# Two heads in the 32 rows of a row group, the first layer's tanh on four rows, and new orders on all engines, in a four-layer conditioned transformer

## The chip, the cores and the metric

One Trainium2 chip, all 8 cores (two dies of four). Each core takes 4 of the 32 sequences and holds all weights; the cores exchange nothing. The metric is the device time in microseconds of the slowest core.

## The reference, cut to what matters

Four transformer layers run one after the other on x (32 sequences x 128 tokens x 144 features, float32); 16 heads of 9 features. Six rows of modulation per sequence come from a conditioning vector c. Layer 0:

```python
mod = silu(c) @ ada_w.T + ada_b
shift_msa, scale_msa, gate_msa, shift_mlp, scale_mlp, gate_mlp = jnp.split(mod, 6, axis=-1)
gate_msa, gate_mlp = jnp.tanh(gate_msa), jnp.tanh(gate_mlp)      # in layer 0 alone
h = modulate(rmsnorm(x, g1, D), scale_msa, shift_msa)
q, k, v = heads(h @ qkv_w.T + qkv_b)
q, k = rmsnorm(q, qg, 9) * 9 ** -0.5, rmsnorm(k, kg, 9)          # in layer 0 alone
o = softmax(q @ k.T) @ v
x = x + gate_msa * (o @ proj_w.T + proj_b)
h2 = modulate(rmsnorm(x, g2, D), scale_mlp, shift_mlp)
x = x + gate_mlp * (gelu(h2 @ fc1_w.T + fc1_b) @ fc2_w.T + fc2_b)
```

Layers 1 to 3 use a layer norm, no tanh and no norm of heads. The last layer reshapes its heads without a transpose, so one of its "heads" mixes tokens; the kernel calls that flow "t" and the other one "a".

## The kernel before

**Tiling.** Every tile has 128 partitions, one per token or per feature. A core works in 8 groups g = 0..7: layer g // 2, two sequences each (b = 0, 1). N is g + 1, P is g - 1. Eight banks of PSUM (128 x 512 float32) are all in use: four hold scores (`S_bank`), four (`E_bank`) are shared by everything else after the table `BANK` (L81 on); `take` waits until the last user of a bank is done.

**A group on TensorE.** `flip_rows` turns the normed rows, `queries_keys_values` (L1181, L1182) makes q, k and v. ScalarE (`pad_heads`, L530), or VectorE in layer 0 (`scale_heads`, L871), spreads the 9 features of each head into `qk_pad`: 32 columns per head, so 512 columns for the queries and 512 for the keys of a sequence. `turn_heads` (L1193) turns them in 4 + 4 transposes of 128 x 128. ScalarE copies the queries out of PSUM (`queries`, L574) and VectorE the keys (`keys`, L878). `scores` (L1219) multiplies them in 16 matmuls of 32 rows: chunk c of 4 in one of 4 row groups j. VectorE takes the maxima (`maxima_of`, L904) into `max_pad`, `flip_max` (L1229) turns them, `shift_queries` (L914) subtracts them from four of the query's 32 rows, which meet a one in the keys. `shifted_scores` (L1241), ScalarE's `exponentials` (L584), `weighted_values` (L1256), `copy_o` (ScalarE, L592), `o_to_tokens` (L1264), `divide` (VectorE, L923 and L925), `flip_o` (L1271, L1272), `copy_oT` (ScalarE, L602 and L604), `project` (L1281, L1282), `residual` (VectorE), then `up` (L1295, L1296), `gelus` (ScalarE, L617) and `down` (L1309). `turn`, `turn_values` and `mixed_values` belong to flow "t".

**Order.** The order on each engine is a list of calls written out by hand: a start and then a loop over g with four branches (g = 0, N in flow "a", N in flow "t", the last group), interleaving group g with the start of N. Each engine runs its list strictly in order, with semaphores between engines. `keep_at_work(n)` and `hold(i, n)` put n transposes of the identity on TensorE whose results nobody reads.

**Start.** SyncE issues the loads of c, of the ada weights and of `w_h` (`load_ada`, `load_main`). ScalarE issues x of groups 0 and 1 and the gains g1, g2, qg, kg (`load_x`, `load_gains`, L448 and L450), then makes exp(-c) (`c_exps`, L465), from which VectorE makes silu(c) (`silus`, L764 to L771). `shifts_of(0)` (L1142, L1143) makes the first shifts and scales, VectorE's `picks` (L776) scales the gains when both have landed, `keep_mods(0)` uses them, `modulated(0, 0)` follows.

**Gates.** `rows_of(0, 0)` makes 4 rows of gates of layer 0, `keep_rows(0, 0)` copies them, SyncE sends them through DRAM to all 128 partitions, and `bend_gates` (L482) takes the tanh of 128 x 576 twice. It stands in ScalarE's list of g = 0 behind `guess_roots(N, 0)` (L515, L518: a Ln and an Exp).

**Tables.** `first_use` (L493) is a one-column activation that makes ScalarE load the table of exp or gelu ahead of its use.

Of the kernel before, what the change touches and what calls it, by code (L numbers as in the profile page):

```python
# [19 lines left out]
GB = 2  # L20
# [17 lines left out]

ROWS = 32
CH = 4  # L40
PADDED = HEADS * ROWS
MAX_ROW, FIRST = 0, CH
ONE_HOT = FIRST + HD
SAME = TOK // HEADS
assert ONE_HOT + SAME <= ROWS
# [64 lines left out]
def blocks_kernel(nc, t, out):  # L110
    ctx = ExitStack()
    with ctx:
# [3 lines left out]
        def ps(name):  # L116
# [39 lines left out]
        qk_pad = [sb(f"qk_pad{b}", [128, 2, PADDED]) for b in range(GB)]  # L156
# [7 lines left out]
        chunk_of = sb("chunk_of", [128, CH])  # L164

        v_aug = [[sb(f"v_aug{i}{b}", [128, HEADS // 2 * V_PAIR]) for b in range(GB)] for i in range(2)]
        max_pad = [sb(f"max_pad{b}", [128, TOK]) for b in range(GB)]
# [31 lines left out]
            "maxes", "pads_clear", "log_table", "c_exp", "silu", "shifts_done", "rows_done", "rows_kept", "mods_kept",  # L199
            "gates_bent", "gates_in0", "gates_in1", "gates_in2", "gates_in3", "gates_out0", "gates_out1", "gates_out2",  # L200
# [35 lines left out]

        def by_head(tile):

            return tile[:, :].rearrange("p (c h t) -> p h c t", c=CH, t=SAME)
# [24 lines left out]
        def _(eng):  # L264
# [4 lines left out]
            def load_ada(l, part=0):  # L269
                cols = slice(0, 6 * DIM) if l else (slice(0, 2 * DIM), slice(2 * DIM, 6 * DIM))[part]  # L270
                done = setup["ada_rest" if part else f"ada{l}"]
                eng.dma_start(w_ada_rem[l][:, cols], t[f"ada{l}"][128:DIM + 1, cols]).then_inc(done, 16)
                eng.dma_start(w_ada[l][:, cols], t[f"ada{l}"][0:128, cols]).then_inc(done, 16)

            def load_main(l, part):
# [5 lines left out]
                done = setup[("w_main", "w_up")[part] + str(l)]  # L281
                eng.dma_start(w_h_rem[l][0:REM + 1, cols], t[f"h_w{l}"][128:DIM + 1, cols]).then_inc(done, 16)
                eng.dma_start(w_h[l][:, cols], t[f"h_w{l}"][0:128, cols]).then_inc(done, 16)
# [69 lines left out]
        def _(eng):  # L353
# [31 lines left out]
            def mixes():  # L385
# [5 lines left out]
                for b in range(GB):  # L391
                    for s in range(2):
# [5 lines left out]
                    eng.tensor_copy(units[:, :, MAX_ROW:MAX_ROW + CH],  # L398
                                    chunk_of[:, :].rearrange("p (o n) -> p o n", o=1).broadcast_to([128, HEADS, CH]))\
# [40 lines left out]
        def _(eng):  # L440
# [11 lines left out]
            def clear_pads():  # L452
                eng.wait_ge(setup["tables"], 1)
                for b in range(GB):
                    eng.activation(qk_pad[b][:, :, :].rearrange("p s n -> p (s n)"),
                                   table_use[:, 0:1].broadcast_to([128, 2 * PADDED]), ACT.Copy).then_inc(setup["pads_clear"], 1)

            def clear_maxima():
                for b in range(GB):
                    eng.activation(max_pad[b][:, :], table_use[:, 0:1].broadcast_to([128, TOK]), ACT.Copy)\  # L460
# [7 lines left out]
            def keep_rows(l, part):  # L468
# [4 lines left out]
                else:  # L473
                    to = mod_rows[:, 0, :].rearrange("s (w k n) -> s w k n", w=2, k=3)[:, :, 2, :]
                    eng.activation(to, bank_of("RW00")[0:SEQS, 0:2 * DIM].rearrange("s (w n) -> s w n", w=2), ACT.Copy)\
                       .then_inc(setup["rows_kept"], 1)

            def bend_gates():

                eng.wait_ge(setup["gates_in0"], 16)  # L480
                for at in range(0, SEQS, GB):
                    eng.activation(gates[:, 0, at:at + GB, :], gates[:, 0, at:at + GB, :], ACT.Tanh)\  # L482
                       .then_inc(setup["gates_bent"], 1)
# [36 lines left out]
            def pad_heads(g, b):  # L520
# [5 lines left out]
                for s in range(2):  # L526
                    src = bank_of(f"QKV{b}")[:, s * DIM:(s + 1) * DIM]
                    if flow_of(g) == "a":
                        to = qk_pad[b][:, s, :].rearrange("p (m a r) -> p a m r", m=8, a=2)[:, :, :, FIRST:FIRST + HD]
                        eng.activation(to, src.rearrange("p (d a m) -> p a m d", a=2, m=8), ACT.Copy)\  # L530
# [38 lines left out]
            def queries(g, b):  # L569
# [4 lines left out]
                eng.activation(qT[b][:, :], bank_of(f"XQ{b}")[:, :], ACT.Copy).then_inc(S[f"qT_ready{b}"], 1)  # L574
# [50 lines left out]
            eng.activation(table_use[:, 1:2], table_use[:, 0:1], ACT.Ln, bias=1.0).then_inc(setup["log_table"], 1)  # L625
            modulated(0, 0)
            square_heads(0, 0)
            values(0, 0)
            square_heads(0, 1)
            values(0, 1)  # L630
            guess_roots(0, 0)
            guess_roots(0, 1)
            clear_maxima()
# [3 lines left out]
            first_use("exp_table", 0, ACT.Exp)  # L637
            for g in range(NG):
                P, N = g - 1, g + 1
                if g == 0:  # L640
# [25 lines left out]
                    copy_oT(g, 1)  # L666
                    keep_rows(3, 0)
                    modulated(g, 1)
# [4 lines left out]
                elif flow_is(N, "a"):  # L673
# [20 lines left out]
                    queries(N, 1)  # L694
                    first_use("gelu_table", g, GELU[layer_of(g)])
                    gelus(g, 0)
                    gelus(g, 1)
                elif ok(N):
# [9 lines left out]
                    values(N, 0)  # L708
                    copy_oT(g, 0)
                    exponentials(g, 1, (1,))  # L710
# [811 lines left out]
```

## Time and profile before

| | us |
|---|---|
| median of 3 runs | 263.65 (263.47 to 263.86) |
| the profiled execution: its time | 262.19 |
| the profiled execution: span of its slowest core (core 7) | 260.6 |
| spans of the 8 cores | 256.8 to 260.6 |
| TensorE, VectorE, ScalarE, GpSimd busy | 230.5, 149.9, 125.9, 29.0 |

"Busy" is the time with at least one instruction under way on the engine. A matmul record lasts from its start until its result is written, so records of pipelined matmuls overlap; the spacing of starts tells what one costs. PEclk is TensorE's granted clock, 1.00 for 2.4 GHz and 0.50 for 1.2 GHz.

### The profile page before, as it was taken

To read this page: it belongs to the slowest core of one execution; us is meant where nothing else is said; L and a number is where in the kernel's file an instruction comes from. 1 tells how busy PE (TensorE), PEld (TensorE's weight loads), DVE (VectorE), ACT (ScalarE), POOL (GpSimd) and SP (SyncE) were. 2 spreads that over 40 slices of the span, in tenths; PEclk is the share of its full clock that TensorE was granted. 3 is DMA by queue.
4 is the path that set the end of the run, shared out by engine and by line. 5 is a ranking of instruction groups with operands and counts; after the bars stand their busy time and mean duration, and the time that the engine had idled before them with its cause. 6 is when DMAs were issued, how large, how long until landed. Compare 5 with 4: busy or idle time off the path is not lost.

```text
span 260.6 us, 7826 instructions; the slowest of 8 cores (256.8 to 260.6 us)
## 1 busy us (share of the span) xinstructions
PE 230.5 (88%) x2524; PEld 170.9 (66%) x2524; DVE 149.9 (58%) x438; ACT 125.9 (48%) x298; POOL 29.0 (11%) x76
## 2 busy tenths in 40 slices
PE   7797996689999899989998999899979987997884
PEld 7654262564775787678756876688658954885683
DVE  4547745546753676368626863686577747852341
ACT  3232266615276418661766166626553546546141
POOL 6240010007010101010000000000000010000000
PEclk9999999759999999999999999999989999999599
DMA  1560833343532000000000000000000000000000
GB/s 27 171 210 26 217 104 101 55 122 78 147 104 5 0 3 3 1 3 3 1 4 3 0 3 1 4 3 0 3 1 3 3 3 3 3 3 23 3 1 23
DMA packets 15032, 9.54 MB, mean 37 GB/s; under 512 B 8641, under 2 KB 13310, under 8 KB 14994
## 3 DMA queue, kind: packets, MB, share of 16 engines
q1 hardware_dynamic: 13874, 8.75, 12.5%
q8 instruction: 22, 0.36, 0.6%
q10 hardware_dynamic: 1120, 0.30, 0.5%
q14 instruction: 16, 0.13, 0.2%
HBM read 8.69 MB, written 0.35 MB: 35 GB/s over the span
## 4 chain that ended last, share of the span: by engine, by line
PE 70%; DVE 9%; issue 8%; ACT 6%; DMA 4%; DVEq 1%; SPq 1%; POOL 1%; POOLq 0%; ACTq 0%
PE S_bank L1219 8%; PE E_bank L1309 8%; PE S_bank L1241 7%; PE E_bank L1295 7%; PE E_bank L1296 6%; PE E_bank L1256 5%; PE E_bank L1181 5%; PE E_bank L1182 4%; PE E_bank L1155 4%; DMA w_h<-in_h_w 4%; PE E_bank L1193 3%; PE E_bank L1281 3%; PE E_bank L1169 2%; PE E_bank L1282 2%; ACT gelu L617 2%
## 5 line engine op out<-in xcount | busy, mean ns | idle before, releaser
L904 DVE TENSOR_REDUCE max_pad<-S_bank 128x4 f32<-128x512 f32 x64 | 40.2, 681 | 8.9 <-PE S_bank L1219 8.7
L415 POOL TENSOR_TENSOR rstd<-var,neg_half 128x1 f32<-128x1 f32 x32 | 17.5, 548 | 217.1 <-DVE var L810 159.7
L584 ACT ACTIVATE probs<-S_bank 128x512 f32<-128x512 f32 x64 | 34.4, 601 | 8.1 <-PE S_bank L1241 8.0
L617 ACT ACTIVATE gelu<-E_bank 128x512 f32<-128x512 f32 (+1 forms) x32 | 13.7, 434 | 48.4 <-PE E_bank L1296 47.9
L1295 PE MATMUL E_bank<-h2T,w_h 128*128 128x128 f32 (+1 forms) x160 | 32.7, 286 | 0.1
L941 DVE TENSOR_TENSOR gated<-E_bank,gates 128x144 f32<-128x144 f32 x32 | 9.8, 305 | 39.0 <-PE E_bank L1282 30.6
L1296 PE MATMUL E_bank<-h2T_rem,w_h_rem 128*128 128x128 f32 (+1 forms) x160 | 30.9, 275 | 0.0
L1295 PEld LDWEIGHTS E_bank<-h2T,w_h 128*128 128x128 f32 (+1 forms) x160 | 22.5, 180 | 4.3 <-issue 2.2
L1309 PE MATMUL E_bank<-w_f,gelu 128*128 128x144 f32 (+1 forms) x160 | 23.7, 295 | 0.6 <-ACT gelu L617 0.6
L1219 PE MATMUL S_bank<-kT,qT 32*128 32x128 f32 x512 | 23.8, 296 | 0.5
L1256 PE MATMUL E_bank<-probs,v_aug 128*32 128x128 f32 x512 | 22.7, 293 | 0.9 <-ACT probs L584 0.4
L1296 PEld LDWEIGHTS E_bank<-h2T_rem,w_h_rem 128*128 128x128 f32 (+1 forms) x160 | 23.4, 181 | 0.0
L1219 PEld LDWEIGHTS S_bank<-kT,qT 32*128 32x128 f32 x512 | 19.7, 195 | 4.8 <-issue 4.0
L1309 PEld LDWEIGHTS E_bank<-w_f,gelu 128*128 128x128 f32 (+1 forms) x160 | 20.5, 190 | 2.7 <-issue 1.3
L1241 PE MATMUL S_bank<-qT,kT 32*128 32x128 f32 x512 | 22.3, 284 | 0.0
L1241 PEld LDWEIGHTS S_bank<-qT,kT 32*128 32x128 f32 x512 | 19.2, 185 | 3.1 <-issue 2.3
L493 ACT ACT_TABLE_LOAD x15 | 19.2, 1283 | 0.3
L1193 PE MATMUL E_bank<-ident,qk_pad 128*128 128x128 f32 x96 | 14.4, 289 | 5.6 <-DVE qk_pad L871 2.8
L1256 PEld LDWEIGHTS E_bank<-probs,v_aug 128*32 128x32 f32 x512 | 12.7, 113 | 8.6 <-issue 6.0
L1181 PE MATMUL E_bank<-w_h,h1T 128*128 128x432 f32 x32 | 15.4, 564 | 1.8 <-DMA w_h<-in_h_w 1.7
L1193 PEld LDWEIGHTS E_bank<-ident,qk_pad 128*128 128x128 f32 x96 | 10.7, 145 | 9.0 <-issue 9.0
L914 DVE TENSOR_TENSOR qT<-qT,E_bank 128x512 f32<-128x512 f32 x16 | 10.9, 683 | 7.6 <-PE E_bank L1229 7.6
(128 smaller groups left out, 334.8 us busy)
## 6 DMA issues: line engine op xcount, KB each, us to landing
gates<-gates_dram SPq DMA_DIRECT2D x4, 576.0 KB, 4.6
w_ada<-in_ada SPq DMA_DIRECT2D x3, 432.0 KB
w_f<-in_f_w SPq DMA_DIRECT2D x4, 288.0 KB
w_h<-in_h_w SPq DMA_DIRECT2D x4, 288.0 KB
w_h<-in_h_w SPq DMA_DIRECT2D x4, 216.0 KB
x<-in_x ACTq DMA_DIRECT2D x2, 144.0 KB, 6.6
w_ada<-in_ada SPq DMA_DIRECT2D x1, 288.0 KB
w_o<-in_o_w SPq DMA_DIRECT2D x4, 72.0 KB
```

The source lines that it names most:

```text
L493: eng.activation(table_use[:, 1 + k:2 + k], table_use[:, 0:1], func).then_inc(S[name], 1)
L584: eng.activation(probs[b][:, j, :], S_bank[j][:, :], ACT.Exp, scale=float(HD) ** -0.5)\
L617: eng.activation(gelu[0:m, t0:t1, b * TOK:(b + 1) * TOK], src, GELU[layer_of(g)])\
L904: eng.tensor_reduce(max_pad[b][:, j * ROWS + MAX_ROW:j * ROWS + MAX_ROW + CH], S_bank[j][:, :].rearrange("p (c k) -> p c k", c=CH), AX_X, ...
L1181: eng.matmul(o, h1T[:, tok], w_h[l][:, 0:3 * DIM], start=True, stop=False)
L1193: ins = eng.transpose(bank[:, cols], qk_pad[b][:, s, cols], ident[:, :])
L1219: ins = eng.matmul(S_bank[j][:, c * TOK:(c + 1) * TOK], unit_rows(qT[b], c, j), unit_rows(kT[b], c, j), start=True, stop=True)
L1241: ins = eng.matmul(S_bank[j][:, c * TOK:(c + 1) * TOK], unit_rows(kT[b], c, j), unit_rows(qT[b], c, j), start=True, stop=True)
L1256: ins = eng.matmul(bank_of(f"O{b}")[ROWS * c:ROWS * (c + 1), a * TOK:(a + 1) * TOK], v, probs[b][:, j, c * TOK:(c + 1) * TOK], start=f == ...
L1295: eng.matmul(o, w_h[l][:, cols], h2T[:, tok], start=True, stop=False)
L1296: ins = eng.matmul(o, w_h_rem[l][:, cols], h2T_rem[:, tok], start=False, stop=True)
L1309: ins = eng.matmul(o, gelu[0:k, T, b * TOK:(b + 1) * TOK], w_f2[l][0:k, T, :], start=T == 0, stop=T == FCT - 1)
```

## The change

`qk_pad` has 16 columns per head instead of 32: 2 x 256 columns per sequence. `turn_heads` then makes 2 + 2 transposes. Each turned row group holds two heads: the keys are used as they are for both, the queries are copied twice, each time scaled by a mask of ones and zeros that keeps one half of the rows. `max_pad` doubles, `flip_max` makes 2 transposes. The tanh of the first gates moves into `keep_rows(0, 0)`; `bend_gates` goes. All lists of calls change.

```diff
-MAX_ROW, FIRST = 0, CH
+PAIR = CH // 2
+MAX_ROW, FIRST = 0, PAIR
+HALF = ROWS // 2
-        qk_pad = [sb(f"qk_pad{b}", [128, 2, PADDED]) for b in range(GB)]
+        qk_pad = [sb(f"qk_pad{b}", [128, 2, PAIR * TOK]) for b in range(GB)]
+        def key_rows(g, b, c, j):
+            return unit_rows(kT[b], c % PAIR if flow_of(g) == "a" else c, j)
# load_ada, load_main: the 128-row part is issued ahead of the 17-row part
# clear_pads, mark_key_rows: half the size; clear_maxima, max_pad: twice
# keep_rows(0, 0)
-bank_of("RW00")[0:SEQS, 0:2 * DIM].rearrange("s (w n) -> s w n", w=2), ACT.Copy)
+bank_of("RW00")[0:SEQS, 0:2 * DIM].rearrange("s (w n) -> s w n", w=2), ACT.Tanh)
# queries
-                eng.activation(qT[b][:, :], bank_of(f"XQ{b}")[:, :], ACT.Copy).then_inc(S[f"qT_ready{b}"], 1)
+                for half in range(2):
+                    cols = slice(half * PAIR * TOK, (half + 1) * PAIR * TOK)
+                    ins = eng.activation(qT[b][:, cols], bank_of(f"XQ{b}")[:, 0:PAIR * TOK], ACT.Identity,
+                                         scale=mask[:, half:half + 1])
# keys
-                eng.tensor_copy(kT[b][:, :], bank_of(f"XK{b}")[:, :]).then_inc(S[f"kT_ready{b}"], 1)
+                eng.tensor_copy(kT[b][:, 0:PAIR * TOK], bank_of(f"XK{b}")[:, 0:PAIR * TOK]).then_inc(S[f"kT_ready{b}"], 1)
# turn_heads
-                    for c in range(CH):
+                    for c in range(PAIR):
# flip_max
-                eng.transpose(bank[:, 0:TOK], max_pad[b][:, :], ident[:, :]).then_inc(S["mt_done"], 1)
+                for h in range(2):
+                    cols = slice(h * TOK, (h + 1) * TOK)
+                    ins = eng.transpose(bank[:, cols], max_pad[b][:, cols], ident[:, :])
# VectorE, new masks(): three small instructions that make mask from ident
# residual waits for gates_in of its layer in layer 0 too
```

The lists, cut to what the prediction speaks of:

```diff
# ScalarE, start
             load_x((0,))
+            load_x((1,))
+            clear_pads()
+            c_exps()
             load_gains()
-            load_x((1,))
-            c_exps()
-            clear_pads()
# ScalarE, g = 0
                     exponentials(g, 1, (0,))
-                    exponentials(g, 1, (1,))
                     square_heads(N, 0)
                     values(N, 0)
+                    exponentials(g, 1, (1,))
                     guess_roots(N, 0)
-                    bend_gates()
+                    copy_oT(g, 0)
                     square_heads(N, 1)
-                    copy_oT(g, 0)
                     exponentials(g, 1, (2,))
                     exponentials(g, 1, (3,))
                     guess_roots(N, 1)
-                    copy_o(g, 1)
                     values(N, 1)
                     queries(N, 0)
+                    copy_o(g, 1)
# ScalarE, N in flow "a": gelus(g, 0) now ahead of first_use("gelu_table"); N in flow "t": both gelus ahead of it;
# last group: first_use("gelu_table") now ahead of copy_oT(g, 1)
# VectorE, start
+            masks()
             statistics(0, 0, 0)
-            silus()
             statistics(0, 0, 1)
             normalise(0, 0, 0)
+            picks()
             normalise(0, 0, 1)
-            picks()
+            silus()
             keep_mods(0)
+            same_tokens()
             modulated(0, 0)
...
             scale_heads(0, 1)
+            keys(0, 0)
+            keys(0, 1)
             keep_mods(1)
-            keys(0, 0)
-            same_tokens()
-            keys(0, 1)
# VectorE, N in flow "a": keys(N, 0) now behind divide(g, 1) and normalise(g, 1, 0); modulated(N, 0) ahead of divide(g, 0)
# TensorE, start
-            keep_at_work(38)
+            keep_at_work(30)
             eng.wait_ge(setup["silu"], 7)
+            keep_at_work(4)
+            flip_rows(0, 0, 0)
             shifts_of(0)
-            flip_rows(0, 0, 0)
-            keep_at_work(11)
+            hold(3, 2)
             flip_rows(0, 0, 1)
             queries_keys_values(0, 0)
             queries_keys_values(0, 1)
-            hold(2, 2)
             shifts_of(1)
             rows_of(0, 0)
-            keep_at_work(3)
+            keep_at_work(14)
# TensorE, g = 0: flip_rows(N, 0, 0) ahead of weighted_values(g, 0, (0,)); project(g, 0) behind weighted_values(g, 1, (2,))
                     weighted_values(g, 1, (3,))
+                    hold(0, 11)
                     turn_heads(N, 0)
                     o_to_tokens(g, 1)
                     turn_heads(N, 1)
# TensorE, N in flow "a" (g = 1 to 4)
                     turn_heads(N, 0)
                     o_to_tokens(g, 1)
-                    turn_heads(N, 1)
+                    hold(0, 5)
                     flip_o(g, 1)
                     flip_rows(g, 1, 0)
+                    turn_heads(N, 1)
                     project(g, 1)
                     scores(N, 0)
...
                     scores(N, 1)
+                    up(g, 1, 0)
                     down(g, 0)
-                    up(g, 1, 0)
                     flip_max(N, 0)
                     up(g, 1, 1)
# TensorE, N in flow "t" (g = 5, 6)
                     o_to_tokens(g, 1)
+                    hold(2, 5)
                     turn_values(N, 0)
# TensorE, last group: project(g, 0) behind weighted_values(g, 1, (1,)); hold(1, 8) is hold(1, 9)
```

## Rows read from the trace of the kernel before

**Rows 1.** The page: span, granted clock in 40 slices.
```profile
span 260.6 us, 7826 instructions; the slowest of 8 cores (256.8 to 260.6 us)
...
PEclk9999999759999999999999999999989999999599
```
**Rows 2.** Busy time and clock in four stretches of core 7.
```profile
45.00:58.00 13.00, 9.17 (x74) 7.18 (x78) 6.06 (x23) 5.79 (x15) 0.55 (x1) 0.68 0.40 82
...
99.00:125.40 26.40, 25.03 (x303) 19.38 (x303) 16.10 (x46) 14.20 (x35) 2.19 (x4) 1.00 0.01 2
...
192.00:196.00 4.00, 3.28 (x16) 2.83 (x16) 3.09 (x7) 2.23 (x9) 0.55 (x1) 0.63 0.02 4
...
232.60:260.60 28.00, 20.92 (x227) 17.22 (x227) 8.05 (x27) 10.30 (x24) 1.10 (x2) 0.88 0.04 12
```
**Rows 3.** The timeline of group 2, from its last weighted values to the next scores.
```profile
110.52 1.09 PE L1193 MATMUL E_bank<-ident,qk_pad 128*128 128x128 f32 x8
...
110.71 0.39 ACT L592 ACTIVATE o_feat<-E_bank 128x256 f32<-128x256 f32 x1 [0.35 <-PE E_bank L1256]
...
111.27 0.60 ACT L574 ACTIVATE qT<-E_bank 128x512 f32<-128x512 f32 x1 [0.17 <-PE E_bank L1193]
...
111.45 0.38 PE L1264 MATMUL E_bank<-ident,o_feat 128*128 128x128 f32 x2
...
112.68 0.31 DVE L925 TENSOR_TENSOR o_tok<-E_bank,o_recip 128x144 f32<-128x144 f32 x1
...
114.44 0.48 PE L1281 MATMUL E_bank<-w_o,oT 128*128 128x144 f32 x2 [0.67 <-ACT oT L604]
...
115.10 1.18 PE L1219 MATMUL S_bank<-kT,qT 32*128 32x128 f32 x32
```
**Rows 4.** The timeline of the same group, between its second up and the next shifted scores.
```profile
125.15 0.30 PE L1229 MATMUL E_bank<-ident,max_pad 128*128 128x128 f32 x1 [0.25 <-ACT gelu L617]
```
**Rows 5.** Group 0: the timeline from the tanh table to the next scores.
```profile
42.47 1.28 ACT L482 ACT_TABLE_LOAD   x1
...
43.76 1.25 ACT L482 ACTIVATE gates<-gates 128x576 f32<-128x576 f32 x2
...
46.15 0.72 PE L1281 MATMUL E_bank<-w_o,oT 128*128 128x144 f32 x2 [2.98 <-ACT oT L604]
...
46.89 1.28 ACT L515 ACT_TABLE_LOAD   x1
...
56.40 2.09 PE L1219 MATMUL S_bank<-kT,qT 32*128 32x128 f32 x32
```
**Rows 6.** The start: the timeline of core 7.
```profile
1.90 5.99 PE L1133 MATMUL S_bank<-ident 128*128 128x128 f32 x38 [1.90 <-POOL ident L358]
...
4.08 1.28 ACT L465 ACT_TABLE_LOAD   x1 [4.08 <-DMA cT_rem<-in_cT]
...
6.52 0.14 DVE L771 TENSOR_TENSOR silu_rem<-cT_rem,c_exp_rem 16x4 f32<-16x4 f32 x1
...
10.61 0.45 ACT L501 ACTIVATE h1T_rem<-E_bank,mod_last 16x128 f32<-16x128 f32 x1 [2.95 <-DVE mod_last L953]
...
13.15 0.96 PE L1181 MATMUL E_bank<-w_h,h1T 128*128 128x432 f32 x2 [1.67 <-DMA w_h<-in_h_w]
...
22.37 0.69 DVE L878 COPY kT<-E_bank 128x512 f32<-128x512 f32 x1 [0.50 <-PE E_bank L1193]
...
23.77 1.17 PE L1219 MATMUL S_bank<-kT,qT 32*128 32x128 f32 x32
```
**Rows 7.** The tile gain: from issue to landing of its two DMAs.
```profile
DMA to landing us min/median/max: 5.0/5.3/5.5
```
**Rows 8.** Core 1, two stretches of the start in which transposes of the identity run.
```profile
2.00:4.00 2.00, 2.00 (x10) 2.00 (x11) 0.87 (x3) 0.00 (x0) 2.00 (x7) 1.00 0.37 76
...
6.00:8.00 2.00, 2.00 (x20) 1.92 (x18) 1.37 (x11) 1.67 (x3) 0.00 (x0) 1.00 0.30 80
```

**Rows 9.** The tile head_gain: the same of its two DMAs, issued behind those of gain.
```profile
DMA to landing us min/median/max: 7.3/8.2/9.1
```

More of the change, by code:

```diff
@@ L163, in blocks_kernel @@
         in_chunk = sb("in_chunk", [128, HEADS])
-        chunk_of = sb("chunk_of", [128, CH])
+        chunk_of = sb("chunk_of", [128, PAIR])
+        in_row = sb("in_row", [128, CH])
+        mask = sb("mask", [128, 2])
         v_aug = [[sb(f"v_aug{i}{b}", [128, HEADS // 2 * V_PAIR]) for b in range(GB)] for i in range(2)]
-        max_pad = [sb(f"max_pad{b}", [128, TOK]) for b in range(GB)]
+        max_pad = [sb(f"max_pad{b}", [128, PAIR * TOK]) for b in range(GB)]
         probs = [sb(f"probs{b}", [128, CH, PADDED]) for b in range(GB)]
@@ L707, in _ @@
                     pad_heads(N, 0)
-                    values(N, 0)
+                    exponentials(g, 1, (1,))
                     copy_oT(g, 0)
-                    exponentials(g, 1, (1,))
                     exponentials(g, 1, (2,))
@@ L758, in same_tokens, with masks @@
                 eng.wait_ge(setup["same"], 3)
-                eng.tensor_reduce(chunk_of[:, :], in_chunk[:, :].rearrange("p (m c) -> p c m", c=CH), AX_X, ALU.add)\
+                eng.tensor_reduce(chunk_of[:, :], in_chunk[:, :].rearrange("p (m c) -> p c m", c=PAIR), AX_X, ALU.add)\
                    .then_inc(setup["same"], 1)
+            def masks():
+                eng.wait_ge(setup["ident"], 2)
+                eng.tensor_reduce(in_row[:, :], ident[:, :].rearrange("p (m r) -> p m r", r=ROWS)[:, :, 0:HALF], AX_X, ALU.add)\
+                   .then_inc(setup["mask"], 1)
+                eng.wait_ge(setup["mask"], 1)
+                eng.tensor_reduce(mask[:, 0:1], in_row[:, :], AX_X, ALU.add).then_inc(setup["mask_half"], 1)
+                eng.wait_ge(setup["mask_half"], 1)
+                eng.tensor_scalar(mask[:, 1:2], mask[:, 0:1], -1.0, 1.0, ALU.mult, ALU.add).then_inc(setup["mask"], 1)
             def silus():
@@ L1000, in _ @@
                     divide(g, 1)
+                    keys(N, 1)
                     normalise(g, 1, 0)
@@ L1003, in _ @@
                     statistics(g, 1, 1)
-                    keys(N, 1)
-                    normalise(g, 1, 1)
                     maxima_of(N, 0, (0,))
                     maxima_of(N, 0, (1,))
+                    normalise(g, 1, 1)
                     maxima_of(N, 0, (2,))
@@ L1190, in turn_heads @@
                         need(eng, f"pad_ready{b}", g, 1)
-                    for c in range(CH):
+                    for c in range(PAIR):
                         cols = slice(c * TOK, (c + 1) * TOK)
@@ L1338, in _ @@
                     shifted_scores(g, 0)
-                    hold(1, 2)
                     flip_max(g, 1)
+                    flip_rows(N, 0, 0)
                     weighted_values(g, 0, (0,))
@@ L1378, in _ @@
                     weighted_values(g, 0, (0,))
+                    flip_rows(N, 0, 0)
                     weighted_values(g, 0, (1,))
@@ L1381, in _ @@
                     weighted_values(g, 0, (3,))
-                    flip_rows(N, 0, 0)
                     shifted_scores(g, 1)
@@ L1413, in _ @@
                     weighted_values(g, 0, (0,))
+                    flip_rows(N, 0, 0)
                     weighted_values(g, 0, (1,))
@@ L1416, in _ @@
                     weighted_values(g, 0, (3,))
-                    flip_rows(N, 0, 0)
                     shifted_scores(g, 1)
@@ L1460, in _ @@
                     o_to_tokens(g, 1)
-                    hold(1, 8)
+                    hold(1, 9)
                     flip_o(g, 1)
```

110 lines of the change are left out of this document (54 added, 56 removed).

## The prediction

> **What bounds the kernel now.** I read the page first: the span and the clock in slices [rows 1]. TensorE is busy for 88% of the span, and its granted clock is full except in the slices 7, 8, 29 and 37, counted from 0. Then I cut core 7 into stretches [rows 2]. In the middle, group 2 takes 26.4 us with TensorE busy for 25.03, VectorE for 16.10 and ScalarE for 14.20: only 1.4 us are free of matmul records, so there TensorE's own work and a few short waits set the time. In group 0 (45 to 58 us) and in the last group (from 232.6) it is otherwise: TensorE waits for other engines, and the clock is at 1.2 GHz for part of the stretch (0.68 of 13 us is 8.3 us at the lower level; 0.88 of 28 us is 6.7 us). The chain in a steady group was read from the timeline [rows 3, 4], that of group 0 in [rows 5], that of the start in [rows 6 to 9]. What the reader is to see in [rows 3]: from 110.52 to 115.10 TensorE turns heads twice, but what ends the stretch is a chain: o copied (110.71), turned (111.45), divided (112.68), turned again, copied, projected (114.44). The second `turn_heads` stood between its links.
>
> The profiled execution took 262.19 us, 1.6 more than its span; the median of the runs is 1.46 above it. I make the sum against 262.19 and add 1.46 at the end.
>
> **Groups 1 to 4, N in flow "a".** Eight transposes start 0.93 us ahead of the next matmul (110.52 to 111.45), so one costs 0.116 us [rows 3]. Per group the change removes 8 (0.93 us), adds 2 in `flip_max` (0.23) and 5 in `hold` (0.58): TensorE's work falls by only 0.12 us. The gain must come from waits. Walked with the durations of [rows 3]: the weighted values end at 110.5, o is copied from 110.71 for 0.39; `o_to_tokens` can start at 111.2, not 111.45, because 4 transposes stand ahead of it and not 8. The division then also starts earlier, as the copy of the keys has moved behind it: o_tok from 112.05, not 112.68. `hold` fills that wait. `flip_o` follows at 112.45, the copy of oT ends near 113.5, and the second `turn_heads` (0.46) stands in the wait for it. `project` starts near 113.75, not 114.44, and `scores(N, 0)` near 114.4, not 115.10: 0.7 us. The wait of 0.25 us for a gelu ahead of `flip_max` [rows 4] goes too, since `up(g, 1, 0)` now comes before `down`; but shifting the queries (about 0.7) is late next, so I count 0.1. Together 0.8 us, times 4: **-3.2**. Bounds: 0.12 per group (work alone) and 1.4 (every wait of [rows 2] gone), so -0.5 to -5.6.
>
> ScalarE now makes two copies of 256 columns for each of queries in place of one of 0.60 [rows 3]. A copy of 256 columns without a mask takes 0.39, so 0.78 is the lower price; no row has a scale per partition at that size, and two copies at the old price (1.20) are the upper. I take 0.85. The queries of sequence 1 are due only when `up(g, 0, 0)` wants their bank, 1.1 us of scores after `project`, and ScalarE has 12 us free per group [rows 2]: nothing, at worst 0.3 per group if it is late there. VectorE's copy of the keys halves (0.69 in [rows 6]); that is within the walk. The gelu table now loads behind the wait for `up` or, if the load does not wait, ahead of it: 1.28 us as in [rows 5], covered because `down(g, 0)` is moved behind `up(g, 1, 0)`, which puts scores and up (some 3.6 us) between.
>
> **Group 0.** ScalarE loads the tanh table (1.28), makes two tanh (1.25) and loads the exp and ln table again (1.28) [rows 5]. In this stretch one load and the two tanh go (2.53 us); one load stays, now at `guess_roots(N, 0)`. TensorE waited 2.98 us for the copy of oT behind them, and the exponentials and `guess_roots(N, 1)` come 1.2 and 2.4 us earlier. Then `copy_o` stands behind `queries(N, 0)`, which waits for heads turned behind `hold(0, 11)` (1.3): that gives back about half a microsecond. `flip_rows(N, 0, 0)` ahead of the first weighted values makes them wait 0.3. My walk puts `scores(N, 0)`, at 56.40 before, near 52.6 if the clock stays up: -3.8, and the matmuls behind it run at full clock (scores took 2.09 where 1.17 is usual [rows 5, 6]): -1.5 more. If the clock falls again it is -2.5. I take **-4.0**, between them; -2 to -5.3.
>
> **Group 5.** Flow "t" has no `turn_heads`; `flip_max` costs 0.23, the reorders cancel. `hold(2, 5)` stands where the clock fell (0.63 over 4 us, or 3 us at 1.2 GHz) [rows 2]; staying up saves at most 1.5. I take **-0.8** (0 to -1.5). Group 6: 0 (0.3 either way).
>
> **Last group.** Two of the four weighted values fill the wait ahead of `project(g, 0)`, and the gelu table loads in a wait. 6.7 us at 1.2 GHz are at most 3.4 to win; TensorE still waits there, so **-1.2** (0 to -2.8).
>
> **The start.** This speaks against the change. VectorE's list now has `picks` ahead of `silus`, and `picks` waits for the two gains, which ScalarE issues only behind `c_exps`. Those end near 5.6 us (the table load from 4.08 for 1.28, and two small exps) [rows 6]. The second gain is then issued near 6.0. It landed 5.0 to 5.5 us after issue before [rows 7], so near 11.3. `normalise`, then `silus` (1.0 us: 5.6 to 6.66) give silu at 12.2, not 6.66. From there: 4 transposes and `flip_rows` (0.9, part at 1.2 GHz, as TensorE has nothing from 7 to 12), the shifts, h1T and the first q, k, v matmul. From TensorE free (7.89) to h1T took 2.7, and h1T 0.9 [rows 6]. So the q, k, v matmul starts near 16.8, not 13.15 (where it waited for `w_h`, which hid 1.7): +3.6. Back come 1.5: the keys of sequence 0 were copied at 22.37, behind the second `scale_heads` and `keep_mods(1)`, and the scores started at 23.77; now they are copied right behind `scale_heads`, in half the time. The tanh of 4 rows (a load, 1.28) stands ahead of `queries(0, 0)`: 0.4 exposed. Sum **+2.5**. Bounds: if the gains land in time, `w_h` alone sets 13.15 as before, and the start gives -1.1; if they take 9.1, as the last of the four small loads did [rows 9], +6.
>
> `masks`, the halved `clear_pads` and `mark_key_rows` lie in waits of the start: nothing. The order of load parts moves one issue (0.35 us): nothing.
>
> **A rule against it.** Core 1 ran 10 transposes from 2 to 4 us and 20 from 6 to 8 us, with nothing but transposes ahead [rows 8]: they did bring the faster level. The Trainium skill ("TensorE: Matmul & The Clock Gate", Part 4: PE-mode transpose) says that transposes do not count as busy work for the clock. By that rule, the trace does not agree, and it is a rival below.
>
> **Sum.** -4.0 - 3.2 - 0.8 - 1.2 + 2.5 = -6.7; 262.19 - 6.7 + 1.46 = **257.0 us**.
>
> **Rivals.**
> - **Early gains, full clock** (0.20): the small loads land soon, as x is out of their way, and the holds keep the clock. Start -0.5, group 0 -5, last group -2.5, the rest as above: -12, so 251.7. Against it: VectorE's wait in [rows 7].
> - **Holds eat the room** (0.12): in groups 1 to 4 only 0.12 us each is saved; TensorE is as busy as before. -4 in all, 259.7. For it: 0.93 removed, 0.81 added.
> - **Transposes do not hold the clock** (0.07): the clock falls where it fell; group 0 gives 2.5, group 5 and the last nothing: -3.2, so 260.5. Against it: [rows 8].
> - **Slower: silu behind the gains** (0.07). Place: VectorE's list at the start. It decides once the second gain takes about 9 us, as in [rows 9]: silu near 16, the clock low through both q, k, v matmuls (2 us more), the start +8; with the groups near their lower bounds (-6): 265.6.
> - **It does nothing** (0.04): turned heads and holds cancel, and what group 0 gains the start loses: 263.6.
>
> **How the numbers follow.** My forecast has 0.50. The range 251.5 to 262.0 takes in the first three rivals; out are the last two (0.11) and the tails of the forecast. A measurement of this kernel tells 0.2% (0.5 us) from no change. Faster: 0.50 + 0.20 + 0.12 + 0.07 = 0.89; same 0.03; slower 0.08, the last rival split between the signs.
>
> **What would show it.** Right: `turn_heads` x48, some 3.7 us from the last weighted values to `scores(N, 0)` in groups 1 to 4 where 4.6 stood; no tanh of 128 x 576, and a clock above 0.9 from 45 to 58 us; the first q, k, v matmul near 16.8 with VectorE idle until the gains land. Wrong: that matmul near 13 (start over-priced), groups still of 26.4 us (the walk failed), or TensorE idle during the holds' places with a low clock.

## The result, and the profile after

The change made the kernel slower: 268.22 us against 263.75 (medians of 4 runs each), ratio 1.019 (95% interval 1.015 to 1.023). In some executions of these kernels one die or one core runs longer at a lower clock, and such executions (the profiled ones of e9 and e13 below are among them) are left out of the ratios, while the times beside the ratios are medians of all executions. The profiled execution took 269.2 us, its slowest core 267.5. The page, answering to [rows 1]:

```profile
span 267.5 us, 7847 instructions; the slowest of 8 cores (259.9 to 267.5 us)
...
PEclk9856799976579999999999999999999999999999
```

The falls of the clock at slices 29 and 37 are gone; those in the first dozen slices are deeper. I took from each core's timeline the first q, k, v matmul and the first shifted-scores matmul of each group; a group is from one to the next. Each kernel has one profiled execution. Medians of the eight cores in us, with the extremes where cores differ:

| | before | after | change |
|---|---|---|---|
| first q, k, v | 12.4 (11.4-13.2) | 18.8 (17.8-19.9) | +6.4 |
| start (to first shifted) | 32.9 (31.0-34.3) | 40.5 (39.2-42.6) | +7.5 |
| group 0 | 37.6 (37.1-38.4) | 38.0 (35.4-40.7) | +0.4 |
| groups 1 to 4 | 107.6 | 105.8 | -1.8 |
| group 5 | 26.9 | 26.3 | -0.6 |
| group 6 | 26.4 | 26.3 | -0.1 |
| last group | 27.6 | 26.0 | -1.6 |

The median core lost 3.5 us. The slowest core went from 260.6 to 267.5, since on it a late start (42.6) met the long form of group 0 (40.6). The start of core 1, answering to [rows 6]:

```profile
4.86 0.35 ACTq L459 DMA_DIRECT2D gain<-in_g  x1
5.24 0.49 ACTq L459 DMA_DIRECT2D gain<-in_g  x1
...
12.74 0.17 DVE L795 TENSOR_SCALAR gain<-gain 128x2 f32<-128x2 f32 x1 [5.14 <-DMA gain<-in_g]
13.80 0.14 DVE L790 TENSOR_TENSOR silu_rem<-cT_rem,c_exp_rem 16x4 f32<-16x4 f32 x1
...
14.09 1.09 PE L1151 MATMUL S_bank<-ident 128*128 128x128 f32 x4 [7.33 <-DVE silu_rem L790]
...
18.80 0.45 ACT L506 ACTIVATE h1T_rem<-E_bank,mod_last 16x128 f32<-16x128 f32 x1 [11.24 <-DVE mod_last L970]
...
19.84 1.78 PE L1199 MATMUL E_bank<-w_h,h1T 128*128 128x432 f32 x2 [0.86 <-ACT h1T L506]
...
28.32 2.98 PE L1151 MATMUL S_bank<-ident 128*128 128x128 f32 x14
...
28.51 0.52 DVE L889 TENSOR_TENSOR qk_pad<-E_bank,hn_rs 128x144 f32<-128x144 f32 x2 [0.17 <-DVE hn_rs L882]
...
31.10 1.06 PE L1211 MATMUL E_bank<-ident,qk_pad 128*128 128x128 f32 x4
...
33.53 1.17 PE L1237 MATMUL S_bank<-kT,qT 32*128 32x128 f32 x32
```

VectorE waits 5.14 us for the gains, of which the second was issued at 5.24 and landed 7.4 later; the silus stand behind them, TensorE waits 7.33 us for the silus, and its next matmuls run at 1.2 GHz (1.78 us where [rows 6] has 0.96). The 14 transposes of `keep_at_work(14)` take 2.98 us, and the heads, ready at 29.03, are turned only at 31.10; the kernel before has 3 transposes there and turns its heads 0.25 us after they are ready. Group 0 on the same core, answering to [rows 5]:

```profile
55.10 0.43 PE L1277 MATMUL E_bank<-probs,v_aug 128*32 128x128 f32 x8 [2.57 <-ACT probs L594]
...
56.84 2.61 PE L1180 MATMUL E_bank<-ident 128*128 128x128 f32 x11
...
64.92 2.09 PE L1237 MATMUL S_bank<-kT,qT 32*128 32x128 f32 x32
66.94 1.60 PE L1173 MATMUL E_bank<-w_ada,silu 128*4 128x432 f32 x2
```

After a wait of 2.57 us the clock falls, so the 11 transposes of `hold(0, 11)` cost 2.61 us and not 1.3, and four pairs of `rows_of(3)` take 1.60 us each. The steady group on core 7 and its last group, answering to [rows 2, 3]:

```profile
109.11 0.27 PE L1187 MATMUL E_bank<-ident,normed 128*16 128x128 f32 x1 [0.40 <-DVE normed L841]
...
114.70 0.66 PE L1211 MATMUL E_bank<-ident,qk_pad 128*128 128x128 f32 x4
...
115.23 0.84 ACT L582 ACTIVATE qT<-E_bank,mask 128x256 f32<-128x256 f32 x2
...
116.22 0.74 PE L1180 MATMUL E_bank<-ident 128*128 128x128 f32 x5 [0.39 <-ACT qT L582]
...
118.12 0.48 PE L1302 MATMUL E_bank<-w_o,oT 128*128 128x144 f32 x2 [0.24 <-ACT oT L614]
...
118.78 1.18 PE L1237 MATMUL S_bank<-kT,qT 32*128 32x128 f32 x32
```

```profile
99.00:125.40 26.40, 25.23 (x304) 19.25 (x303) 15.71 (x45) 14.45 (x36) 2.19 (x4) 1.00 0.01 2
...
234.00:260.00 26.00, 18.80 (x229) 15.23 (x229) 8.24 (x27) 10.35 (x24) 1.10 (x2) 0.97 0.04 13
```

From the first turned heads to the scores it is 4.08 us, where 4.58 stood. But TensorE now waits 0.40 us for normed rows at 109.11, a wait that the kernel before does not have there, so the turned heads start 12.0 us into the group and not 11.6; and from the scores to the next group it is 10.3 us in both kernels. Group 2 as a whole went from 26.5 to 26.4 us. Busy time did not fall either (25.23 against 25.03 in a window of 26.4 us), as the holds put back what the transposes gave. In the last group the clock is at 0.97, not 0.88.

### The profile page after: what moved, and what is told of

The parts are those of the page before. It is cut to its first block, busy times and chain, and to the rows that moved or that the text cites. A ratio compares the mean times of both kernels' runs of the same rounds, so it can differ in the third digit from the quotient of the medians.

```text
span 267.5 us, 7847 instructions; the slowest of 8 cores (259.9 to 267.5 us)
## 1 busy us (share of the span) xinstructions
PE 235.2 (88%) x2528; PEld 172.5 (64%) x2528; DVE 149.0 (56%) x441; ACT 124.8 (47%) x308; POOL 28.7 (11%) x72
## 3 DMA queue, kind: packets, MB, share of 16 engines
q1 hardware_dynamic: 13874, 8.75, 13.2%
## 4 chain that ended last, share of the span: by engine, by line
PE 72%; DVE 9%; issue 8%; DMA 4%; ACT 3%; POOL 1%; DVEq 1%; POOLq 0%; ACTq 0%; SPq 0%
PE E_bank L1330 8%; PE S_bank L1237 8%; PE E_bank L1316 8%; PE E_bank L1317 6%; PE E_bank L1199 6%; PE E_bank L1173 5%; PE S_bank L1262 5%; PE E_bank L1200 4%; PE E_bank L1277 3%; DMA gain<-in_g 3%; PE E_bank L1302 2%; PE E_bank L1180 2%; PE E_bank L1187 2%; PE E_bank L1249 2%; PE E_bank L1303 2%
## 5 line engine op out<-in xcount | busy, mean ns | idle before, releaser
L923 DVE TENSOR_REDUCE max_pad<-S_bank 128x4 f32<-128x512 f32 x64 | 40.5, 681 | 11.6 <-PE S_bank L1237 11.5
L594 ACT ACTIVATE probs<-S_bank 128x512 f32<-128x512 f32 x64 | 34.4, 611 | 4.6 <-PE S_bank L1262 3.7
L1316 PE MATMUL E_bank<-h2T,w_h 128*128 128x128 f32 (+1 forms) x160 | 34.0, 295 | 0.0
L1317 PE MATMUL E_bank<-h2T_rem,w_h_rem 128*128 128x128 f32 (+1 forms) x160 | 31.7, 281 | 0.0
L627 ACT ACTIVATE gelu<-E_bank 128x512 f32<-128x512 f32 (+1 forms) x32 | 13.2, 432 | 34.9 <-PE E_bank L1317 34.9
L1316 PEld LDWEIGHTS E_bank<-h2T,w_h 128*128 128x128 f32 (+1 forms) x160 | 23.4, 186 | 5.2 <-issue 2.8
L1317 PEld LDWEIGHTS E_bank<-h2T_rem,w_h_rem 128*128 128x128 f32 (+1 forms) x160 | 24.3, 188 | 0.0
L1277 PE MATMUL E_bank<-probs,v_aug 128*32 128x128 f32 x512 | 20.4, 280 | 2.6 <-ACT probs L594 2.6
L1262 PE MATMUL S_bank<-qT,kT 32*128 32x128 f32 x512 | 21.3, 283 | 0.0
L1262 PEld LDWEIGHTS S_bank<-qT,kT 32*128 32x128 f32 x512 | 18.4, 186 | 3.6 <-issue 3.5
L1199 PE MATMUL E_bank<-w_h,h1T 128*128 128x432 f32 x32 | 16.9, 611 | 0.9 <-ACT h1T L506 0.9
L1277 PEld LDWEIGHTS E_bank<-probs,v_aug 128*32 128x32 f32 x512 | 12.2, 109 | 8.0 <-issue 6.1
L1151 PE MATMUL S_bank<-ident 128*128 128x128 f32 x48 | 8.9, 364 | 9.2 <-DVE silu_rem L790 7.3
L1200 PE MATMUL E_bank<-w_h_rem,h1T_rem 128*128 128x432 f32 x32 | 15.4, 567 | 0.0
```

What stands on the lines that cost most here:

```text
L594: eng.activation(probs[b][:, j, :], S_bank[j][:, :], ACT.Exp, scale=float(HD) ** -0.5)\
L627: eng.activation(gelu[0:m, t0:t1, b * TOK:(b + 1) * TOK], src, GELU[layer_of(g)])\
L923: eng.tensor_reduce(max_pad[b][:, :].rearrange("p (h r) -> p h r", h=2)[:, :, j * ROWS + MAX_ROW:j * ROWS + MAX_ROW + PAIR], S_bank[j][:, ...
L1199: eng.matmul(o, h1T[:, tok], w_h[l][:, 0:3 * DIM], start=True, stop=False)
L1200: eng.matmul(o, h1T_rem[:, tok], w_h_rem[l][:, 0:3 * DIM], start=False, stop=True).then_inc(S["qkv_done"], 1)
L1262: ins = eng.matmul(S_bank[j][:, c * TOK:(c + 1) * TOK], key_rows(g, b, c, j), unit_rows(qT[b], c, j), start=True, stop=True)
```

## Experiments

Ratios are against the kernel before, run on the same chip (95% intervals). Each execution's time is that of its slowest core.

**1. Is the start the cause?** Three kernels: after with the gains issued early, after with the silus ahead, and before with the gains late.

```diff
 e1 (after)              e2 (after)              e3 (before)
 load_x((0,))           +silus()                 load_x((0,))
+load_gains()            picks()                -load_gains()
 load_x((1,))            normalise(0, 0, 1)      load_x((1,))
 clear_pads()           -silus()                 clear_pads(); c_exps()
 c_exps()                                       +load_gains()
-load_gains()                                    and VectorE: statistics, normalise,
                                                 picks, normalise, then silus
```

> The kernel after, with the gains' two transfers issued on ScalarE's queue right behind those of x (0,*), as before, instead of behind x (1,*), the clears of the pads and the exponentials of c; nothing else is changed. Theory A (the gains' late landing holds picks, and behind picks the silus, the shifts and everything): gains land near 6.5 instead of 12.6 us, first QKV near 14 instead of 19.8, first shifted scores 4 to 6 us earlier, time 261 to 264, under the kernel before's 263.7 or at it. Rival B (the late start is only slack: group 0 has another floor, its holds and clock falls, and takes it back): start earlier by as much, group 0 longer by as much, time 267 to 269. Rival C (the start is late for VectorE's new order and TensorE's holds, not for the gains): QKV stays above 17.5, time 266 to 268.

> The kernel after, with silus ahead of picks and of the second normalise on VectorE; the gains still land at 12.6 us. Theory A in its form that the price is the order (silus queued behind a wait for the gains): shifts of layer 0 start near 8 to 9, first QKV near 14, and only scale_heads waits for the gains' picks, which come at 12.7, before it is needed at 16: time 261 to 264, as with early gains. If instead the late landing hurts by itself through picks ahead of keep_mods and modulated: QKV near 17, time 265 to 267. Rival B: time 267 to 269.

> The kernel before, with the gains' transfers issued behind x (1,*), the clears and c's exponentials, and with statistics, normalise and picks ahead of silus on VectorE, as the change orders them; all else as before. Theory A: first QKV from 13.2 to 18.5 to 20, time +5 to +8, 269 to 272. Rival B (slack taken back in group 0): 264 to 266. Rival C: +1 to +2, 265 to 266.

Measured: e1 262.74 us, 0.999 (0.994 to 1.004); e2 262.98, 0.999 (0.994 to 1.004); e3 270.17, 1.027 (1.019 to 1.035). Median first q, k, v: 13.9, 13.4 and 18.6 us; median start 36.4, 34.4, 40.2. In e1, core 0, the gains are issued first, and VectorE still waits for them a little, with the silus behind:

```profile
8.21 0.17 DVE L795 TENSOR_SCALAR gain<-gain 128x2 f32<-128x2 f32 x1 [1.43 <-DMA gain<-in_g]
...
9.27 0.14 DVE L790 TENSOR_TENSOR silu_rem<-cT_rem,c_exp_rem 16x4 f32<-16x4 f32 x1
```

In e2, core 6, the gains still come late, and only `picks` waits for them:

```profile
7.77 0.63 PE L1151 MATMUL S_bank<-ident 128*128 128x128 f32 x4 [0.84 <-DVE silu_rem L790]
...
11.37 0.17 DVE L795 TENSOR_SCALAR gain<-gain 128x2 f32<-128x2 f32 x1 [3.74 <-DMA gain<-in_g]
```

Either repair takes about 5 us off; the same two edits put into the kernel before cost it about 7. Theory A holds, B and C fall. The start of e1 is still 3.5 us later than before's, so the late landing is not all of it: its silu comes at a median of 9.4 us, where before's comes at 6.7, since the silus still stand behind `picks`.

**2. The parts without the orders.** After, with every order of before (start, groups, weight transfers); packing, masks and four-row tanh remain.

> The kernel after with every order of the kernel before put back on all engines (start, groups, last group, and the order of the weight transfers): the 16-row packing, the masks, the two copies for the queries, the second transpose of the maxima and the tanh on four rows are what is left of the change, with the masks made right behind VectorE's first clears. Theory A (the parts themselves gain what the groups after the start show, 2 to 6 us, and the orders of the start lose 6 to 10): 258 to 262. Rival D (the packing gains nothing or loses, since the two copies and the two transposes cost what the eight transposes less and the shorter copies save; the groups' gain is the orders'): 263 to 266.

Measured: 265.04 us, 1.008 (1.004 to 1.013), inside D's 263 to 266 and outside A's 258 to 262. A window as long as group 2, core 7, and the turned heads in it:

```profile
99.00:125.40 26.40, 24.45 (x293) 18.17 (x290) 15.49 (x45) 14.39 (x37) 2.19 (x4) 1.00 0.01 2
```
```profile
111.98 0.63 PE L1211 MATMUL E_bank<-ident,qk_pad 128*128 128x128 f32 x4 [0.53 <-ACT qT L582]
...
113.87 0.48 PE L1302 MATMUL E_bank<-w_o,oT 128*128 128x144 f32 x2 [0.68 <-ACT oT L614]
```

The wanted saving is there (24.45 us busy, 25.03 before; cut at the group's own ends, core 4, it is 24.69 against 25.14), but the group took 26.5 us at the median, as before: TensorE waits 0.53 us for the masked queries (0.29 before for the plain ones), and 0.68 for oT, as in [rows 3] (0.67). Groups 1 to 4 together gained 0.7, and group 6 lost 1.1, with the clock down for part of it. In group 0 three cores took 40.6 to 40.8 us (37.1 to 38.4 before): cut into slices of 2 us, the clock was down in 3 to 11 of them, on the cores of before in 2 to 7.

**3. What tanh alone is worth** (before, with the two edits).

```diff
-  ...rearrange("s (w n) -> s w n", w=2), ACT.Copy)
+  ...rearrange("s (w n) -> s w n", w=2), ACT.Tanh)
-                    bend_gates()
```

> The kernel before with the first layer's gates bent by tanh on their four rows as these are copied out of PSUM, and without bend_gates; nothing else of the change. The prediction's own term, by its working: group 0 shorter by about 4 us (2 to 5.3), since two table loads and sixteen large tanh leave ScalarE's path to oT: first shifted scores of group 0 to those of group 1 33 to 35.5 instead of 37.4, time 258.5 to 261.5. Rival B (the time saved is turned into TensorE idle time, the clock falls deeper and the wait moves to VectorE or to the other exponentials): group 0 36.5 to 38, time 262 to 264. Rival C (none: the tanh was in a gap): 263.5.

Measured: 262.21 us, 0.997 (0.994 to 0.999): rival B. Core 3:

```profile
41.01 1.28 ACT L515 ACT_TABLE_LOAD   x1 [0.98 <-DVE hn_floor L843]
```
```profile
44.01 0.48 PE L1277 MATMUL E_bank<-w_o,oT 128*128 128x144 f32 x2 [1.71 <-ACT oT L604]
...
54.42 2.09 PE L1215 MATMUL S_bank<-kT,qT 32*128 32x128 f32 x32
56.44 1.44 PE L1151 MATMUL E_bank<-w_ada,silu 128*4 128x432 f32 x2
```

and core 0 of the kernel before:

```profile
44.38 0.48 PE L1281 MATMUL E_bank<-w_o,oT 128*128 128x144 f32 x2 [2.95 <-ACT oT L604]
...
54.21 1.18 PE L1219 MATMUL S_bank<-kT,qT 32*128 32x128 f32 x32
```

One table load is left (one went, not two as the expectation has it), and the wait for oT is 1.71 us, not 2.95. Counted from the first shifted scores (31.89 here, 30.99 there), `project` starts at 12.1 instead of 13.4, so the gain there is 1.3 us. It lasts through the waits behind it: the second `project` starts at 21.3, not 22.6. At `scores` it is 0.7 (22.5 against 23.2), as that `project` runs at 1.2 GHz here, and so do the scores (2.09 us, there 1.18). By the medians of the eight cores it is 1.3 at the first `project`, 1.2 at the second, 0.9 at `scores`, and group 0 ends up at 37.2, 0.4 shorter.

**4. The rest of the start, and group 0's hold.** e5: all three start lists of before, the rest after. e8: both repairs of part 1. e7: e5 without `hold(0, 11)`. e6: e5 with it moved:

```diff
                     weighted_values(g, 1, (1,))
+                    hold(2, 8)
                     weighted_values(g, 1, (2,))
                     project(g, 0)
                     weighted_values(g, 1, (3,))
-                    hold(0, 11)
```

> The kernel after with the start's three lists of before put back (gains right behind x, silus second on VectorE, 38, 11 and 3 transposes on TensorE, hold(2, 2)), and the masks behind the first clears; the packing, the tanh and all orders from group 0 on are those of after. With gains alone early, or silus alone ahead, the time was 262.7 and 263.0, and the first shifted scores still came at 36.4 and 34.4 (medians of the cores) against 32.9 before. Theory A (the rest of the start's orders carries the other 1.5 to 3.5): first shifted scores at 33 to 33.5, group 0 35.9 to 40.6 by core, groups 1 to 6 as after, time 259.5 to 261.5. Rival B (the slowest core is set by which core falls into the long low clock in group 0, 40.6, whatever the start): 261.5 to 263.

> The kernel after with both repairs at once: gains issued right behind x (0,*) and silus ahead of picks and the second normalise; all else as after. If the two repairs are the same wait taken away twice, this is as each alone: first QKV 12.5 to 13.5, first shifted scores 33.5 to 35, time 261 to 263. If they add (theory A2: late gains also delay the head gains and the scaling of heads by 1 to 2 us, seen as 36.4 and 34.4 in the first shifted scores): 259.5 to 261.5.

> As the kernel with before's start, without group 0's hold(0, 11). In the trace of after the 11 transposes take 2.61 us at half clock, ahead of turn_heads. Theory A (the hold comes behind the fall and costs time at half clock without lifting it): group 0 shorter by 0.5 to 2, time 258 to 260. Rival B (the hold is what keeps the clock of the next 10 us on the cores of the short mode): more cores in the long mode, group 0 at 38 to 42, time 261 to 264.

> As the kernel with before's start, but with group 0's hold(0, 11) moved ahead of weighted values (1, (2)), where TensorE waits 2.57 us for the exponentials, on bank 2 and with 8 transposes. Theory A (the granted clock falls after that wait, and what runs in it prevents the fall): the long mode of group 0 (40.6) goes, group 0 under 38 on all cores, time 257 to 259.5. Rival B (bank 2 is given free only when oT is copied, some 0.7 us before the wait ends, so that the transposes come too late and delay the values): group 0 as long as with the hold where it was or longer, time 260 to 263.

| | time | ratio | start, median | group 0 by core |
|---|---|---|---|---|
| e5 | 260.71 | 0.992 (0.989-0.996) | 35.7 | 35.6-40.6 |
| e8 | 261.35 | 0.989 (0.985-0.992) | 33.0 | 35.3-40.7 |
| e7 | 260.63 | 0.987 (0.983-0.992) | 35.3 | 35.8-38.2 |
| e6 | 259.24 | 0.983 (0.979-0.987) | 33.5 | 35.8-38.0 |

With both repairs (e8) the median start is before's again, 33.0 against 32.9. That they add (theory A2) is borne out by the times, as the ratio of e8 is below those of e1 and e2 with intervals apart. The starts alone would not carry it for e2: e5, e6, e7 and e14 share their start lists, and their medians go from 33.5 to 35.7. e7, at 260.63, is just above its theory A.

The long form of group 0 showed on one core of e5, and on none of e6 or e7. Moving the hold took 0.9% off e5, with intervals apart (e6), and leaving it out did not do so clear of the noise (e7). In e6 (core 1) rival B's delay was there:

```profile
45.24 1.06 PE L1180 MATMUL E_bank<-ident 128*128 128x128 f32 x8 [1.79 <-ACT oT L614]
46.23 0.42 PE L1277 MATMUL E_bank<-probs,v_aug 128*32 128x128 f32 x8
```

The transposes begin only when 1.79 us of the wait are over, but at full clock (1.06 us for 8).

**5. Combinations.** e9: e8 with the moved hold. e11: e9 without `hold(0, 5)` and `hold(2, 5)`. e12: e5 with before's lists for group 0 as well.

> The kernel after with three edits: gains issued right behind x (0,*), silus ahead of picks and the second normalise, and group 0's hold(0, 11) moved into the wait for the exponentials as hold(2, 8). Theory A (late start and the clock's fall in group 0 are two costs that add): start as with both repairs (first shifted scores 31.3 to 34.5), group 0 at 36 to 38 on all cores and none at 40.6, time 257 to 259, 0.975 to 0.983 of the kernel before. Rival B (what the slowest of eight cores draws in the start and in group 0 leaves no more than one of the two): 259.2 to 261.5, as with one of them.

> As the kernel with both start repairs and the moved hold, without hold(0, 5) in groups 1 to 4 and hold(2, 5) in group 5. Theory A (those five transposes keep the granted clock at full speed through the turns of the heads, or cost nothing since TensorE waits there): without them a group of 1 to 4 has 0 to 0.3 us less if the clock stays, or 0.8 to 2 more if it falls as in group 5 of the kernel before (27.34 against 26.51); group 5 27.3 instead of 26.3. Rival B (the holds eat room, 0.12 us a transpose): groups 1 to 5 shorter by 0.3 to 0.6 each, time 1.5 to 3 less than with them.

> The kernel after with before's lists for the start and for group 0 on all three engines (hold(1, 2), no hold(0, 11)); packing and tanh in it, groups 1 to 7 as after. Against the kernel with before's start alone (260.7, group 0 35.6 to 40.6) it tells what group 0's new order is worth. Theory A (the order with its hold shortens the stretch at low clock): group 0 36.4 to 40.8 as in the kernel with all orders of before, median 1 to 2 above the 36.9, time 262 to 263.5. Rival B (group 0's order is worth nothing and the gain is in groups 1 to 7 alone): 260 to 261.

Measured: e9 259.88 us, 0.989 (0.986 to 0.992): rival B's number. Beside e8 (0.989 as well) the moved hold gained nothing, so its gain over e5 does not carry over to the other start. One core of e9 still took 40.5 us in group 0. e11 258.88, 0.986 (0.981 to 0.992): groups 1, 2, 3 and 5 as with the holds, only group 4 fell from 26.28 to 25.97, and the clock stayed at full speed in them: the group holds neither keep the clock nor cost much. e12 261.50, 0.995 (0.992 to 0.998), between its two theories: 0.8 us above e5, with overlapping intervals, and group 0's median 37.3 against 36.9. What the new order of group 0 is worth is not clear of the noise.

**6. The clock in the start.** Both kernels have before's start lists, the moved hold and no group holds; they differ in TensorE's start.

```diff
 e13                                  e14
 shifts_of(1)                         hold(2, 2)
 rows_of(0, 0)                        shifts_of(1)
 keep_at_work(14)                     rows_of(0, 0)
 turn_heads(0, 0)                     keep_at_work(3)
                                      turn_heads(0, 0)
```

> The kernel after with before's start lists on ScalarE and VectorE, on TensorE before's start with keep_at_work(14) ahead of turn_heads(0, 0) as in after (before: hold(2, 2) and keep_at_work(3)), the moved hold(2, 8) in group 0, and no hold(0, 5) and hold(2, 5). Theory A (the clock falls behind TensorE's waits of the start as well, and 14 transposes ahead of the turned heads cover the wait of 1.30 us for the padded heads): first shifted scores at 31.3 to 33 on most cores, none at 36 to 38, group 0 at 35.8 to 38, time 256 to 258. Rival B (11 more transposes, 1.3 us at full clock, delay the turned heads and the fall comes from somewhere else): first shifted scores 33.5 to 37, time 258.5 to 260.5.

> The same, with TensorE's start as before (hold(2, 2), keep_at_work(3)). Theory A: first shifted scores 32.7 to 37.7 as with the moved hold and the group holds (259.2), groups 4 shorter by 0.25, time 258.5 to 259.5, 1.5 to 2.5 above its neighbour. Rival B: the two are within 0.5 of each other.

Measured: e13 257.79 us, 0.972 (0.966 to 0.979); e14 260.07, 0.987 (0.983 to 0.991). Windows of e14, core 2, then of e13, core 1:

```profile
20.00:24.00 4.00, 2.43 (x23) 1.61 (x26) 2.83 (x14) 2.43 (x7) 0.00 (x0) 0.75 0.10 32
24.00:28.00 4.00, 4.00 (x28) 1.05 (x24) 2.48 (x4) 0.00 (x0) 0.00 (x0) 0.50 0.03 10
```
```profile
20.00:24.00 4.00, 3.43 (x41) 1.76 (x42) 3.15 (x13) 1.50 (x5) 0.00 (x0) 1.00 0.08 28
24.00:28.00 4.00, 4.00 (x42) 1.45 (x40) 2.12 (x5) 1.04 (x2) 0.00 (x0) 1.00 0.48 124
```

What stands ahead of the scores in e14, core 2, and in e13, core 1:

```profile
21.40 0.81 PE L1211 MATMUL E_bank<-ident,qk_pad 128*128 128x128 f32 x4 [1.30 <-DVE qk_pad L889]
```
```profile
17.61 1.75 PE L1151 MATMUL S_bank<-ident 128*128 128x128 f32 x14
```

In e14, core 2, TensorE waits 1.30 us for the padded heads ahead of its turn, and all eight cores fall to 1.2 GHz in this part of the start, for 2 to 8 slices of 2 us; in e13 seven cores do not fall in it, and the start's median is 31.4 us (34.6 in e14). In e13 the heads are turned 0.9 us after they are ready, as the 14 transposes stand ahead of them; what follows at 2.4 GHz repays that. Theory A holds, though e14 is 0.6 us above the range given for it, and e13 beats both kernels of the case. It is not at its floor: its fastest core took 251.2 us, while one core of the profiled run took 43.3 us in group 0 and 259.8 in all.

## Why the prediction was wrong

The forecast of 257.0 us had the wrong sign, and 268.2 is outside the range of 251.5 to 262.0. By its steps:

- **The start (+2.5; measured +7.5) is the step that failed first.** The mechanism was named there and once more as the slower rival (start +8, 265.6), which had 0.07. What was mis-sized: the second gain was issued at 5.24 (I said 6.0), but took 7.4 us to land on core 1 (5.8 the first; 4.9 to 8.0 over the cores), where I used the 5.0 to 5.5 of [rows 7]. Those were issued ahead of x (1,*); [rows 9], a little later in the same queue, has 7.3 to 9.1, and the 7.4 is at its lower end. Silu came at 13.9, not 12.2, and q, k, v at 19.8 on that core, not 16.8; at the median q, k, v lost 6.4 us, where I had 3.6. Behind it I had 1.1 us coming back, and 1.1 more were lost. I priced the 7 us in which TensorE waits as if nothing followed from it but 0.9 us "part at 1.2 GHz"; on core 1 it took 13.7 us from q, k, v to the scores (10.6 on core 7 before). And I put the 14 transposes ahead of `turn_heads`, where 3 stood, at nothing: on core 1 they ran at 1.2 GHz and the heads waited 2.1 us behind them, so the 1.5 us for the earlier keys never showed there. Undoing the cause (e1, e2, e8) and adding it to before (e3) both show it.
- **Group 0 (-4.0; measured +0.4 at the median, -2.2 to +3.1 by core, against before's median) failed as well.** I took 2.53 us of ScalarE's work off the path. Alone, the tanh gave 1.3 us at `project` and 0.4 at the group's end (e10); on the core shown the difference went with matmuls at 1.2 GHz. That the clock would "stay up" behind the hold was an assumption without a row: the hold stands behind the fall, and three of eight cores stayed at 1.2 GHz for 13.6 us more.
- **Groups 1 to 4 (-3.2; measured -1.8).** The walk was right where it was made: 4.08 us, not 4.58, from turned heads to scores (I said 3.7 for 4.6). What failed is that I let the rest of the group stay as it was: the turned heads came 0.4 later in it, behind a wait of 0.40 us for normed rows, and from the scores on nothing was gained, as the gelu's wait of 0.25 went but the second transpose of the maxima took its place. Why those rows come late is open. The price of the masked copies was right (0.84, I took 0.85). TensorE waited 0.39 us for one of them ahead of `hold(0, 5)`, but that cost little: without the holds (e11) groups 1 to 3 are as long.
- **Group 5 (-0.8; -0.6), group 6 (0; -0.1) and the last group (-1.2; -1.6)** were about right in size. For group 5 that was luck: I gave the gain to `hold(2, 5)`, and without it (e11) the group takes the same 26.3 us with the clock up. The reasons given for the last group were not tested.
- **Rivals.** "Transposes do not hold the clock" is refuted at the start by e13 against e14. The rule in the Trainium skill ("TensorE: Matmul & The Clock Gate", Part 4: PE-mode transpose), by which transposes do not count as busy work, does not agree with these runs: 14 of them in place of 3 kept the level at 2.4 GHz on seven of eight cores. [rows 8] alone did not show it: they have 10 and then 20 transposes in 2 us, but a granted clock of 1.00 in both. Against early gains I named a wait of VectorE in [rows 7], which show only the time to landing.
- **Across the steps:** I made the sum on one core's path. The time is that of the slowest of eight cores, and once two stretches can each fall into a long form, the slowest takes the bad one: the median core lost 3.5 us, the slowest 6.9.

## What to carry to other kernels

When an order puts a consumer of a small load ahead of the chain that feeds TensorE, price the load by the slowest row of its kind, and try it with the load issued first: here one moved line was worth 5 us. Work taken off TensorE ahead of a wait may only lengthen the wait: in e4 TensorE was 0.45 us less busy in group 2, and the group was as long. Filler work belongs in or ahead of the wait, where it can keep the clock (e13 against e14), and not after it, where it runs at 1.2 GHz (11 transposes in 2.61 us). With several cores, compare the spread of a stretch over the cores, not its median alone.

## What the runs showed of the hardware

Cores with nearly the same work in the same kernel took different clocks. In e2, core 7 (group 0 of 34.9 us) and core 2 (40.6) both wait for the same exponentials (2.64 and 2.57 us) and fall; by 55 us core 7 is back at full clock, and core 2 has fallen again:

```profile
55.00:57.00 2.00, 1.26 (x8) 0.86 (x8) 0.60 (x3) 1.73 (x6) 0.00 (x0) 1.00 0.18 66
57.00:59.00 2.00, 2.00 (x37) 1.14 (x35) 1.22 (x5) 0.02 (x1) 0.00 (x0) 1.00 0.04 14
```
```profile
55.00:57.00 2.00, 1.80 (x10) 1.15 (x9) 0.00 (x0) 1.17 (x4) 0.00 (x0) 0.50 0.15 28
57.00:59.00 2.00, 2.00 (x33) 1.75 (x34) 1.43 (x6) 0.00 (x0) 0.00 (x0) 0.50 0.73 274
```

What decides between the two stays open; the long form came with `hold(0, 11)` in place (after, e1, e2, e5, e8), and also without it (e4, e12, one core each of e9 and e13). The kernels with 32 columns per head (before, e3, e10) never showed it: their group 0 took 38.9 us at most. The load of a function table came behind the semaphore wait of the activation that needs it and not in the wait: 0.98 us of idle time, then the load of 1.28 (e10, above).
